# The values by probabilities at the end of ten attention steps, next to the next head's transposes

**Profiler page.** The page is one execution under the profiler, slowest core; times in us unless marked ns, Lnnn a source line. Parts: engine busy times, 40 slices in busy tenths (PEclk is TensorE's granted clock), DMA queues, the critical chain, the costliest instruction groups (busy, mean ns, idle before and its releaser), DMA issues.

```text
span 192.9 us, 3746 instructions; the slowest of 8 cores (191.8 to 192.9 us)
## 1 busy us (share of the span) xinstructions
PE 185.0 (96%) x1240; PEld 166.1 (86%) x1240; DVE 137.5 (71%) x311; ACT 135.5 (70%) x302; POOL 131.7 (68%) x92
## 2 busy tenths in 40 slices
PE   7789999999999999999999999999999999999992
PEld 2348878898998898798999899898899999999992
DVE  2678998888868777676778688768795383563863
ACT  3185878998798999687788878955876376674420
POOL 0425279898978999996876994631299869777300
PEclk9999999999999999999999999999999999999999
DMA  6899981997303006206900020000007854720001
GB/s 144 231 285 336 315 264 23 265 302 231 109 0 109 3 0 134 90 0 176 245 19 0 0 83 3 0 0 3 0 14 235 238 168 108 225 75 10 0 0 54
DMA packets 6914, 21.70 MB, mean 112 GB/s; under 512 B 880, under 2 KB 1392, under 8 KB 6896
## 3 DMA queue, kind: packets, MB, share of 16 engines
q1 hardware_dynamic: 6896, 21.47, 38.7%
HBM read 21.20 MB, written 0.26 MB: 111 GB/s over the span
## 4 chain that ended last, share of the span: by engine, by line
PE 62%; POOL 13%; issue 7%; DVE 7%; ACT 5%; DMA 3%; SPq 1%; ACTq 0%; DVEq 0%; POOLq 0%
PE PS L497 17%; PE PS L499 16%; PE PS L498 15%; POOL rot_lo L1508 5%; PE PS L625 4%; DMA id_f<-ident 3%; POOL rot_f L1535 3%; POOL v_lo L1508 3%; PE PS L611 3%; POOL gu_lo L1508 2%; ACT rot_hi L884 2%; ACT prob L969 1%; DVE PS L1248 1%; PE PS L504 1%; DVE sinx L1240 1%
## 5 line engine op out<-in xcount | busy, mean ns | idle before, releaser
L1508 POOL TENSOR_TENSOR rot_lo<-rot_f,rot_hi 128x768 fp32r<-128x768 f32 (+1 forms) x15 | 26.6, 1770 | 12.0 <-ACT rot_hi L884 12.0
L1508 POOL TENSOR_TENSOR gu_lo<-raw_gu,gu_hi 128x768 fp32r<-128x768 f32 x16 | 29.8, 1869 | 6.7 <-ACT gu_hi L884 3.5
L1535 POOL TENSOR_TENSOR rot_f<-cosx,sinx 128x768 f32<-128x768 f32 x14 | 25.9, 1850 | 0.3 <-DVE sinx L1241 0.3
L1248 DVE CUSTOM_DVE_ANT_0 PS<-PS,mask 128x512 f32<-128x512 f32 (+1 forms) x32 | 17.5, 576 | 11.9 <-PE PS L499 11.7
L969 ACT ACTIVATE prob<-PS,negmax 128x256 f32<-128x256 f32 (+1 forms) x31 | 17.7, 575 | 10.4 <-DVE negmax L1248 10.3
L1508 POOL TENSOR_TENSOR qk_lo<-raw_qk,qk_hi 128x512 fp32r<-128x512 f32 x16 | 20.7, 1292 | 5.3 <-ACT qk_hi L884 5.3
L497 PE MATMUL PS<-h_hi,qk_hi 128*128 128x256 f32 (+1 forms) x62 | 21.1, 341 | 0.2 <-POOL qk_lo L1508 0.2
L1237 DVE TENSOR_TENSOR cosx<-PS,rope_sb 128x768 f32<-128x768 f32 x16 | 15.3, 956 | 8.1 <-PE PS L499 8.1
L499 PE MATMUL PS<-h_hi,qk_lo 128*128 128x256 f32 (+1 forms) x62 | 20.8, 335 | 0.0
L498 PE MATMUL PS<-h_lo,qk_hi 128*128 128x256 f32 (+1 forms) x62 | 20.8, 335 | 0.0
L497 PE MATMUL PS<-h_hi,gu_hi 128*128 128x256 f32 x72 | 20.8, 288 | 0.0
(11 more groups left out here) (184 smaller groups left out, 579.0 us busy)
## 6 DMA issues: line engine op xcount, KB each, us to landing
raw_gu<-wgu SPq DMA_DIRECT2D x8, 768.0 KB, 6.5
raw_qk<-wqk SPq DMA_DIRECT2D x7, 512.0 KB, 5.1
raw_d<-wd SPq DMA_DIRECT2D x8, 384.0 KB, 4.8
raw_v<-wv SPq DMA_DIRECT2D x4, 512.0 KB, 9.2
raw_o<-wo SPq DMA_DIRECT2D x4, 512.0 KB, 9.4
xn<-x SPq DMA_DIRECT2D x2, 256.0 KB, 4.2
wcols_sb<-wcols SPq DMA_DIRECT2D x2, 256.0 KB, 5.8
raw_qk<-wfirst SPq DMA_DIRECT2D x2, 256.0 KB, 8.0
```

Source lines behind the costliest of these rows:

```text
L1248: nc.vector.tensor_tensor_reduce(s, s, mask[:, T - KEYS[t]:T], -1.0, 3e38, ALU.add, ALU.min, negmax[:, m % 2, t:t + 1]).then_inc(maxed, 1)
L1508: return nc.gpsimd.tensor_tensor(dst, src, hi.bitcast(F32), ALU.subtract)
L1535: nc.gpsimd.tensor_tensor(rot_f[:, :], cosx[:, :], sinx[:, :], ALU.add).then_inc(rotated, 1)
```

**Timings so far.**

| what | value |
|---|---|
| time, median of 2 runs | 202.88 us (194.70 and 211.06) |
| the profiled execution: time, span of its slowest core | 194.66 us, 192.9 us |
| TensorE matmuls busy | 185.0 us (96%) |
| TensorE weight loads busy | 166.1 us (86%) |
| VectorE, ScalarE, GpSimd busy | 137.5 us, 135.5 us, 131.7 us |
| share of the chain that ended last: TensorE, GpSimd, VectorE, ScalarE | 62%, 13%, 7%, 5% |
| granted TensorE clock, mean of the span | 1.000 (core 3: 0.998) |

**Computes.**

```python
q = rope(einsum('bim,mhd->bhid', h, wq)); k = rope(einsum('bim,mhd->bhid', h, wk))
v = einsum('bim,mhd->bhid', h, wv)
s = einsum('bhid,bhjd->bhij', q * mult, k * mult) - 1e30 * (i < j)
p = softmax(s, axis=-1)
o = einsum('bhij,bhjd->bhid', p, v)
r = einsum('bhid,hdm->bim', o, wo)
x = x + ga * r
```

**Modification.**

`JOINED` holds the steps with one piece of values or none between step 2 and step 13: 2 to 7 and 9 to 12, ten in all. In them TensorE calls `attend_v(j - 1)` last, behind the piece of values and `project_o(j - 2)`, so that the next instructions are `turn_prob(j)` of the following step. ScalarE calls `out_high(j - 1)` and the copy of the piece of values last, behind the splits of value and expert weights that some steps have. All other orders stay: ScalarE splits the output weights (`split_o`) behind the keys' splits (`split_qk`) in both kernels.

```diff
+        JOINED = [j for j in range(2, H - 2) if len(VALUES[j]) <= 1]
...
                 project_qk(j + 2)
                 if j > 1 and early:
                     project_v(PIECES.index(VALUES[j][0]))
-                if j > 0:
+                if j > 0 and j not in JOINED:
                     attend_v(j - 1)
                 if j < 2 or not early:
                     for piece in VALUES[j][early:]:
                         project_v(PIECES.index(piece))
...
                     project_o(j - 2)
                     for piece in VALUES[j][1:]:
                         project_v(PIECES.index(piece))
+                if j in JOINED:
+                    attend_v(j - 1)
...
                 if j > 0:
                     for t in tiles(j):
                         scale(j, t)
-                if j > 0:
+                if j > 0 and j not in JOINED:
                     out_high(j - 1)
                 if j == H - 3:
                     split_o(H - 1)
                     last_rot_high(0)
-                for piece in VALUES[j][early:] if j > 0 else []:
-                    v_copy(PIECES.index(piece))
+                if j not in JOINED:
+                    for piece in VALUES[j][early:] if j > 0 else []:
+                        v_copy(PIECES.index(piece))
                 if j in VALUE_TURNS:
                     split_v(*VALUE_TURNS[j])
                 for turn in EXPERT_TURNS.get(j, []):
                     split_expert(*turn)
+                if j in JOINED:
+                    out_high(j - 1)
+                    for piece in VALUES[j]:
+                        v_copy(PIECES.index(piece))
```

**Predicted.** TensorE, nearly always at work in the heads, was taken to bound the kernel by its instruction order. Of at most 10 x 0.09 = 0.9 us, seven steps leave about 0.6 us: 194.7 becomes 194.1 us, range 193.0 to 196.0.

**Outcome.** About level: a run takes 0.46% less time than it did.

| what | before | after |
|---|---|---|
| ratio of the times, 95% interval | 1 | 0.9954 [0.9941, 0.9967] |
| time, median | 195.24 us (11 runs) | 194.10 us (14 runs) |
| the profiled execution: span of its slowest core | 192.9 us (core 0) | 192.0 us (core 5) |
| TensorE matmuls busy | 185.0 us | 183.7 us |
| VectorE, ScalarE, GpSimd busy | 137.5, 135.5, 131.7 us | 137.1, 135.3, 131.6 us |

The change makes the kernel 0.46% faster, 0.9 us of some 194.7 us (0.6 to 1.2 us by the interval).

A forecast was written before the change was run, and what follows sets the result against it.

The forecast's parts named there:

- One return less per step saves 0.09 us: TensorE in ten heads: one return from plain float32 to float32r instead of two, about 0.09 us each, at most 0.9 us.
- the two rows that the prediction compared: TensorE's first value product behind the eight matmuls, at 76.41, and its follower at 76.73: 0.32 us, next pair 0.22 us.
- GpSimd's stretch takes the gain of two or three steps: From 61.48 to 77.73 GpSimd's low parts of rotated heads hold TensorE back; its gain there becomes waiting.
- ScalarE's earlier splits: They feed GpSimd sooner, but it has hardly a gap there to fill; no separate size was given.
- Seven steps carry the gain: Seven of the ten changed heads keep 0.09 us each, leaving about 0.6 us at the end.
- The slack for the second score tile holds: Six transposes and the first score tile give about 1.3 us for the attended tile's high and low parts.
- the chain that could make the kernel slower: Attended tile 1.2 us or more later; 0.5 us beyond the slack in ten heads gives 199.5 us; over 2% slower: 0.04.

**Why the prediction was right on the time and half right on the cause.**

A step of a head is taken here from the start of the transposes of one head's probabilities to that of the next; steps 1 to 13, from the first head turned on, hold nearly all of the gain.

**The main cause.** The kernel became 0.9 us faster for two reasons, of which the larger was not foreseen. First, the eight values-by-probabilities matmuls stood at a point where they waited about 0.12 us for ScalarE's exponential of the same step; at the end of the step that has long been over. With the matmuls moved late but kept apart from the transposes, steps 1 to 13 fell from 90.43 to 89.97 us (means of cores 0, 3, 5 and 7), 0.45 us of the 0.78 us that the whole change saved there (89.64 us). That the wait is there was shown by one more 0.12 us matmul in each of the ten steps: in steps 3 and 9 to 12, which took 6.54 us before, it left them at 6.55 us when it stood ahead of the eight, and made them 6.66 us when it stood behind. Second, the place next to the transposes saves one return to float32r, for the other 0.33 us.

**One return less per step saves 0.09 us: the step that was mis-sized.** The return does cost that (the two rows that the prediction compared differ by 0.10 us, other pairs by 0.08 to 0.09 us: 0.20 us from the first float32r product to the second where 0.12 us is usual, and 0.32 us where 0.23 us is usual), and the change removes it. But in steps 3 and 9 to 11 the adjacency alone, measured as the difference between the eight late matmuls apart from the transposes and next to them, is 0.04 to 0.06 us: the eight take 1.15 us in front of transposes and 1.11 us in front of a float32r product. Step 2, where the eight matmuls waited for nothing before either, saves the same 0.05 us by the change. In step 4 the difference is 0.05 to 0.12 us by core, but on the cores with 0.11 or 0.12 us some 0.05 us of it is a second score tile that comes late in the run with the matmuls apart (0.17 us from its first product to the next, where 0.12 us is usual). A joined step still saved 0.15 to 0.17 us, because the wait was added to it, which the prediction did not see. It took the 1.19 us of the eight matmuls for their work, when 0.08 us of it was waiting, and 0.03 to 0.04 us more stood ahead of them.

**GpSimd's stretch takes the gain of two or three steps: right.** Steps 5 to 8 took 29.51 us before and 29.50 us after, 29.54 us with steps 5, 6 and 7 left in the order of before, and 29.48 us with the kernel before given 0.12 us more of TensorE's work behind the eight matmuls in each of those three. In that stretch GpSimd works without a gap, and whatever TensorE gains or loses comes out in the length of its wait in step 8 for `rot_lo`, the low parts of the rotated heads. ScalarE's earlier splits did not feed GpSimd to any effect: with ScalarE's part of the change alone, steps 1 to 13 stayed at 90.41 us.

**Seven steps carry the gain: nearly right.** Six did, with 0.05 to 0.17 us each (steps 2, 3, 4 and 9 to 11); the seventh, step 12, lost 0.04 us on core 5.

**The slack for the second score tile holds: right for most steps, wrong for one on the path.** The prediction named the chain that could make the kernel slower: late attended tile, its high part on ScalarE, its low part on VectorE, then the score. In step 12 it came about. ScalarE had put the expert split of 0.83 us ahead of the high part, the score started 0.13 us late and needed 0.07 us more for its first product, and a step of 6.38 us became 6.58 us. With ScalarE's order put back that delay was gone, but over all 13 steps only 0.08 us came of it, since step 13 grew by 0.12 us: by the trace TensorE waits there for GpSimd's low part of the keys' weights. The same delay came in step 6 (7.34 us), where GpSimd's stretch swallowed it. The price in the sum was 0.2 us once, and not the 0.5 us in each of ten heads for which the prediction named 199.5 us (5 us on 194.7 us are 199.7 us).

**The sum.** 0.6 us was forecast, 0.9 us measured (0.6 to 1.2 by the interval), and 0.79 us of it is seen in the 13 steps. That the time came out so near is in part luck: a term that was too large (0.09 us where 0.04 to 0.06 us was typical) met one that was missing (the wait of 0.12 us).

Why the wait exists: the attended tile lies in the same bank as the score tile that the exponential reads, in other columns. The Trainium skill, "PSUM — Partial Sum Buffer", section "PSUM bank collisions raise a hardware error", states that no two of TensorE, ScalarE and VectorE may be in the same bank on the same partitions at once, even at disjoint columns, and that semaphores have to guard by bank (and group of partitions) and not by address. The wait in this kernel follows that rule; no run here shows a collision.

**What to carry to other kernels.**

Read a busy TensorE from start to start, and compare an instruction group with its twin in a place where nothing can hold it: eight matmuls that take 1.19 us in one step and 1.11 us in another hold a wait that no idle column shows. To find out whether a suspected short wait is real, put a small piece of work ahead of it and, as a control, behind it: it is free in one place only. When work is moved late on one engine, look at what the next engine in its chain has queued ahead of its own part, and move on TensorE alone what needs no other engine to be moved.

**What the runs showed of the hardware that was not expected.**

A wait of TensorE of about 0.12 us left no idle time of the matmuls in any view: the row of the eight has 0.0 us on both pages. The idle time ahead of their weight loads does not tell it either: 1.1 us before and 0.7 us after, but 1.1 us again with the matmuls late and apart, where they wait for nothing. The wait came out as a first matmul that starts 0.03 to 0.04 us late and a group that is 0.08 us longer. In the weight loads of the kernel before, the load starts only 0.03 us ahead of the matmul (103.38 and 103.41); after, where nothing is waited for, 0.12 us ahead (104.05 and 104.17):

```profile
103.14 0.19 PEld L499 LDWEIGHTS PS<-h_hi,qk_lo 128*128 128x128 f32 x1
103.38 1.28 PEld L625 LDWEIGHTS PS<-probT,vals 128*128 128x128 f32 x8
```

```profile
103.94 0.19 PEld L501 LDWEIGHTS PS<-o_hi,ao_lo 128*128 128x128 f32 x1
104.05 1.29 PEld L627 LDWEIGHTS PS<-probT,vals 128*128 128x128 f32 x8
```

So the wait holds the weight load, which is otherwise hidden behind the product ahead of it. The Trainium skill, "Perfetto Trace Analysis", section "Tensor Engine Instruction (MATMUL, LD_WEIGHTS)", states that the profiler's start of a TensorE instruction lies behind its semaphore wait and that its end is an estimate from its size; by that the overlapping ends hide the wait, and these rows agree.

The late weight load alone proves no wait, however. The first float32r product behind plain float32 shows it too, where nothing is waited for. In the kernel before its load starts 0.03 us ahead of the product (110.48 and 110.51):

```profile
110.48 0.19 PEld L497 LDWEIGHTS PS<-v_hi,h_hi 128*128 128x128 f32 x1
110.51 0.36 PE L497 MATMUL PS<-v_hi,h_hi 128*128 128x256 f32 x1
```

So only the pair of runs with the extra matmul ahead and behind told the wait from a price of the order itself.

Entering plain float32 from float32r cost nothing that the rows resolve (0.12 to 0.13 us between starts, as between two float32r products), while leaving it cost 0.08 to 0.09 us for products of 256 and of 512 columns alike.
